# First block's column maximum turned and spread by TensorE; the later ones rearranged between VectorE and ScalarE

### What does this kernel compute?

```python
x = x + gnn(layernorm(x), adj, Wq, Wk, Wv)       # x: 3327 x 256
x = x + moe_ffn(layernorm(x), router_w, w1, b1, w2, b2)

def gnn(n, adjacency, Wq, Wk, Wv):
    q, k, v = n @ Wq.T, n @ Wk.T, n @ Wv.T
    mask = adjacency.T
    scores = where(mask, q @ k.T, -1e30)
    attn = where(mask, softmax(scores, axis=1), 0.0)
    return attn @ v
```

### What was edited?

For the first half (b = 0), TensorE turns `block_max` with four 128 x 128 transposes after the scores of unit 13 and their neighbouring preparation, VectorE reduces the result to four columns, and TensorE spreads them with four more transposes after the scores of unit 14. The VectorE steps `turn_max`, `quarter_max`, `join_max` and `spread_max` of that half are gone. For the later halves ScalarE makes the four small copies (`gather_max`). At the start of an even b, `turn_max` and `quarter_max` go ahead of the shift, and the mask goes ahead of `spread_max`. For the last, narrow half `turn_max` and `quarter_max` move from the end of the half to unit 169, and the copies stand behind that unit's exponentials.

```diff
+            def turn_first_max():
+                pe.wait_ge(block_max_ready, 1)
+                for i in range(4):
+                    mm = pe.transpose(max_ps[:, i * P:(i + 1) * P], block_max[:, i * P:(i + 1) * P], ident[:])
+                mm.then_inc(first_max_turned, 1)
+
+            def spread_first_max():
+                pe.wait_ge(tile_max_ready, 1)
+                for i in range(4):
+                    mm = pe.transpose(shift_ps[:, i * P:(i + 1) * P], tile_max[:, i:i + 1].to_broadcast([P, P]), ident[:])
+                mm.then_inc(max_spread, 1)
...
+                if s == UNITS:
+                    turn_first_max()
+                if s == UNITS + 1:
+                    spread_first_max()
...
+            def gather_max(b):
+
+                n = W // 32
+                act.wait_ge(tile_max_ready, b + 1)
+                for i in range(4):
+                    copy(max_ps[0:32, i * n:(i + 1) * n], tile_max[i * 32:(i + 1) * 32]).then_inc(max_gathered, 1)
...
+                if u == 0 and 1 < b < HALVES:
+                    gather_max(b - 1)
                 if 0 <= s - SHIFT_AT < ALL:
                     exps(s - SHIFT_AT)
+                if u == 0 and b == HALVES:
+                    gather_max(b - 1)
...
+            def first_maximum():
+                dve.wait_ge(first_max_turned, 1)
+                v.tensor_reduce(tile_max[:, 0:4], max_ps[:].rearrange("p (t k) -> p t k", t=4), AX.X, ALU.max) \
+                    .then_inc(tile_max_ready, 1)
...
-                dve.wait_ge(tile_max_ready, b + 1)
-                for i in range(4):
-                    v.tensor_copy(max_ps[0:32, i * n:(i + 1) * n], tile_max[i * 32:(i + 1) * 32]).then_inc(max_gathered, 1)
-                dve.wait_ge(max_gathered, 4 * b + 4)
+                dve.wait_ge(max_gathered, 4 * b)
...
-                shift_first = u == 0 and b % 2 == 0 or b == HALVES and u in (0, 2) or h == 0
+                new_block = u == 0 and b % 2 == 0 and 0 < b < HALVES
+                shift_first = new_block or b == HALVES and u in (0, 2) or h == 0
+                if new_block:
+                    turn_max(b - 1)
+                    quarter_max(b - 1)
                 if shift_here and shift_first:
                     shift(h)
-                if u == 0 and b % 2 == 0 and 0 < b < HALVES:
+                if new_block:
+                    join_max(b - 1)
+                if u == 0 and b == HALVES:
                     turn_max(b - 1)
                     quarter_max(b - 1)
-                    join_max(b - 1)
-                    spread_max(b - 1)
                 if s == UNITS:
 
-                    join_max(0)
-                    spread_max(0)
+                    first_maximum()
                 if s < ALL:
                     mask(s)
+                if new_block:
+                    spread_max(b - 1)
...
-                if u == 12 and b % 2 == 0 and s < ALL:
+                if u == 12 and b % 2 == 0 and 0 < b < WIDE:
                     turn_max(b)
                     quarter_max(b)
```

More of the change, by code:

```diff
@@ L251, in build @@
         tile_max_ready = sem("tile_max_ready")
+        first_max_turned = sem("first_max_turned")
         max_gathered = sem("max_gathered")
@@ L1190, in drop @@
                 dve.wait_ge(shift_copied, half)
-                dve.wait_ge(max_turned, half + 1)
+                dve.wait_ge(max_turned, half)
                 v.tensor_tensor(block_max[:], shift_sb[:], shift_ps[:], ALU.subtract).then_inc(drop_made, 1)
@@ L1253, in keep_max @@
                 if u == UNITS - 1:
-                    at_least(dve, max_turned, b)
+                    if b > 0:
+                        dve.wait_ge(first_max_turned, 1)
+                        at_least(dve, max_turned, b - 1)
                     if b % 2 == 0:
@@ L1281, in _ @@
             statistics(5)
+            def first_maximum():
+                dve.wait_ge(first_max_turned, 1)
+                v.tensor_reduce(tile_max[:, 0:4], max_ps[:].rearrange("p (t k) -> p t k", t=4), AX.X, ALU.max) \
+                    .then_inc(tile_max_ready, 1)
             def turn_max(b):
                 dve.wait_ge(block_max_ready, b + 1)
-                at_least(dve, max_spread, b)
+                dve.wait_ge(max_spread, b)
                 v.transpose(max_ps[:], block_max[:]).then_inc(max_turned, 1)
             def quarter_max(b):
-                dve.wait_ge(max_turned, b + 1)
+                dve.wait_ge(max_turned, b)
                 v.tensor_reduce(tile_max[:], max_ps[:].rearrange("p (c k) -> p c k", k=32), AX.X, ALU.max) \
@@ L1309, in spread_max @@
                 m = n if b < WIDE else n // 2
-                dve.wait_ge(max_joined, 4 * b + 4)
-                at_least(dve, shift_copied, b)
+                dve.wait_ge(max_joined, 4 * b)
+                dve.wait_ge(shift_copied, b)
                 joined = max_ps[:, 4 * n:4 * n + m]
```

### Where does the old version spend its time?

One profiled execution on the slowest core, in us unless ns is written; L12 is line 12 of the kernel. 1 busy time (PEld: TensorE's weight loads), 2 busy tenths in 40 slices (PEclk: granted clock), 3 DMA queues, 4 the chain that ended last, 5 costly groups with the idle time before them and its releaser, 6 DMA issues.

```text
span 699.7 us, 11347 instructions
## 1 busy us (share of the span) xinstructions
PE 687.8 (98%) x3979; PEld 596.2 (85%) x3979; DVE 542.5 (78%) x1061; ACT 341.7 (49%) x636; POOL 338.5 (48%) x304
## 2 busy tenths in 40 slices
PE   8989999999999999999999999999989999999998
PEld 6768788888888888888888878888979999999998
DVE  6988777869697798879888998888888644574745
ACT  4647343544543354443443544443547854565552
POOL 4639585744847365762838556573765400000000
PEclk9999999999999999999999999999999999999999
DMA  8101101120112102111111202012032722222111
GB/s 270 51 15 35 53 23 42 35 89 21 31 49 75 47 20 76 35 46 45 50 46 35 91 19 75 20 61 76 16 126 87 271 91 92 76 91 76 62 46 47
DMA packets 32074, 45.71 MB, mean 65 GB/s; under 512 B 3984, under 2 KB 17040, under 8 KB 32016
## 3 DMA queue, kind: packets, MB, share of 16 engines
q1 hardware_dynamic: 32016, 44.97, 20.2%
HBM read 31.33 MB, written 13.63 MB: 64 GB/s over the span
## 4 chain that ended last, share of the span: by engine, by line
PE 83%; POOL 6%; issue 6%; DVE 4%; ACT 0%; DVEq 0%; POOLq 0%
PE score_ps L629 11%; PE score_ps L631 11%; PE score_ps L630 11%; PE attn_ps L726 8%; PE attn_ps L727 7%; PE attn_ps L731 7%; PE attn_ps L629 5%; PE attn_ps L630 5%; PE attn_ps L631 5%; POOL pT_lo L566 4%; DVE ring L1179 1%; POOL ring L561 1%; PE max_ps L629 1%; PE shift_ps L640 1%; PE max_ps L631 1%
## 5 line engine op out<-in xcount | busy, mean ns | idle before, releaser
L566 POOL TENSOR_TENSOR pT_lo<-ring,pT_hi 128x512 fp32r<-128x512 f32 x163 | 212.9, 1312 | 187.1 <-ACT ring L992 179.6
L991 ACT ACTIVATE pT_hi<-ring 128x512 fp32r<-128x512 f32 x169 | 106.2, 628 | 243.6 <-DVE ring L1325 223.0
L629 PE MATMUL score_ps<-qT_hi,xnT_hi 128*128 128x512 f32 (+1 forms) x470 | 168.3, 358 | 5.8 <-DVE ring L1179 4.8
L1179 DVE SCALAR_TENSOR_TENSOR ring<-edges_sb,score_ps 128x512 f32<-128x512 uint8 x169 | 114.9, 683 | 68.5 <-PE score_ps L631 60.6
L631 PE MATMUL score_ps<-qT_hi,xnT_lo 128*128 128x512 f32 (+1 forms) x470 | 166.6, 354 | 0.0
L630 PE MATMUL score_ps<-qT_lo,xnT_hi 128*128 128x512 f32 (+1 forms) x470 | 165.8, 353 | 0.0
L726 PE MATMUL attn_ps<-pT_hi,xn_hi 128*128 128x512 f32 (+1 forms) x310 | 117.3, 383 | 0.0
L727 PE MATMUL attn_ps<-pT_hi,xn_lo 128*128 128x512 f32 (+1 forms) x310 | 115.1, 376 | 0.0
L629 PEld LDWEIGHTS score_ps<-qT_hi,xnT_hi 128*128 128x128 f32 x470 | 88.6, 188 | 21.4 <-issue 4.6
L992 ACT ACTIVATE ring<-ring 128x512 f32<-128x512 f32 x169 | 104.1, 616 | 0.0
L631 PEld LDWEIGHTS score_ps<-qT_hi,xnT_lo 128*128 128x128 f32 x470 | 88.5, 188 | 13.4
(11 more groups left out here) (210 smaller groups left out, 1137.8 us busy)
## 6 DMA issues: line engine op xcount, KB each, us to landing
edges_sb<-in_edges SPq DMA_DIRECT2D x26, 256.0 KB, 2.7
xhatT_out<-r_sb SPq DMA_DIRECT2D x26, 256.0 KB, 2.3
edges_sb<-in_edges SPq DMA_DIRECT2D x13, 320.0 KB, 2.9
x<-in_x SPq DMA_DIRECT2D x13, 256.0 KB, 2.7
x_out<-x SPq DMA_DIRECT2D x13, 256.0 KB, 2.0
qT_hi<-xhatT_out SPq DMA_DIRECT2D x13, 256.0 KB, 2.7
qT_lo<-xhatT_out SPq DMA_DIRECT2D x13, 256.0 KB, 3.0
ring<-x_out SPq DMA_DIRECT2D x13, 256.0 KB, 5.7
```

The lines of the kernel that those rows point to most:

```text
L566: g.tensor_tensor(pT_lo[:, h % 3], slot(h), pT_hi[:, h % 3], ALU.subtract).then_inc(probs_split, 1)
L629: pe.matmul(out_ps, lhs[0], rhs[0], start=start, stop=False)
L991: a.activation(pT_hi[:, h % 3], slot(h), ACT.Exp, scale=1 / TINY).then_inc(exp_hi_out, 1)
L1179: v.scalar_tensor_tensor(out=slot(s), in0=edges_here, scalar=1.0, in1=score_ps[s % 2][:], op0=ALU.subtract, op1=ALU.add).then_inc(masked, 1)
```

### How long did it take before?

| | |
|---|---|
| time, median of 3 runs | 702.76 us (702.63 to 703.36) |
| profiled execution, its own time | 701.48 us |
| its span in the trace | 699.7 us |
| TensorE matmuls busy (PE) | 687.8 us, 98% |
| VectorE busy (DVE) | 542.5 us, 78% |
| ScalarE busy (ACT) | 341.7 us, 49% |
| GpSimd busy (POOL) | 338.5 us, 48% |
| TensorE in the chain that ended last | 83% |

### Faster or slower?

New time over old: 0.988, so faster.

The kernel takes 694.25 us (694.02 to 694.68) against 702.69 us before, measured on the same chip: ratio 0.988, 95% interval 0.9862 to 0.9897. That is 8.4 us faster. The profiled executions took 701.48 and 694.25 us, so 7.2 us of the gain can be followed through the traces.

What follows compares the result with a forecast made beforehand. The prediction took TensorE to bound the kernel (matmuls busy 98% of the span). Gains of 3.85 and 0.6 us less 0.3 us lost gave 4.15 us off 702.76 us: 698.6 us, range 697.3 to 701.0 us.

Steps and rivals of the forecast that it cites:

- the first boundary: End of the first half: the 3.12 us TensorE pause and 1.65 us of low clock go; net gain about 3.85 us.
- The transposes: Eight added on TensorE at the first half's end: about 1.2 us lost, some 0.3 us taken back for a short wait.
- The second boundary: TensorE's 0.60 us wait for a mask goes, as the mask comes over a microsecond earlier: 0.6 us gained.
- At the boundaries from 100 to 480 us TensorE never waited on VectorE, so copies and reordering bring nothing: Boundaries between 100 and 480 us: no TensorE wait on VectorE, so no gain from copies or reordering.
- The narrow half: Last half, where TensorE already waits 2.0 us on GpSimd's low parts: moved turn, reduction and copies lose 0.3 us.
- The feared loss: Six boundaries: shift 1.4 us later, TensorE waits 0.9 us each, 5.4 us lost, 704.0 us; slower by over 0.2%: chance 0.04.

### Why was the prediction right in its direction and half the size?

The kernel went from 702.69 to 694.25 us, 8.4 us, where 4.15 us (to 698.6 us, with 697.3 to 701.0 as the range) were forecast; it lies below the range. In the two traces the gain is 7.24 us, 3.1 us more than forecast: 0.6 us at the first boundary, 0.3 at the second, 1.4 at the boundaries for which nothing was put down, and 0.8 at a wait ahead of the narrow half that the sum left out.

**Main cause.** At the end of the first half VectorE ran a chain of turn, reduction, copies, small reductions and turn back ahead of one mask, and TensorE stood for 3.12 us for it and then worked at half its clock. With TensorE turning and spreading this one maximum and all else as before, the kernel took 697.78 us against 701.96: 4.2 us, half of the gain. The other half is the later halves: with the copies by ScalarE and the new order there alone it took 698.44 us, 3.5 us less. The two add up to the whole (0.66% and 0.56%, beside 1.20%). Which of them is larger the times do not settle, as their intervals overlap; in the traces it is 4.5 us against 3.0.

**The first boundary: mechanism right, 0.6 us small.** Forecast were 3.12 us of pause plus 1.65 us of low clock, less 0.9 us for eight transposes, about 3.85 us. The traces give 4.46 us. The pause cost 3.28 us: the matmul behind it started 3.51 us after its forerunner, where 0.23 is the steady distance. The low clock cost 1.54 us: with useless products put into the pause, the mask as late as before, the matmuls after it started 0.23 us apart and not 0.43, and that much came back. The transposes were overpriced: the first four fit wholly into a wait that was there, and the next four pushed the following scores from a possible 42.77 to 43.12 us, 0.35 us. The Trainium skill, "TensorE: Matmul & The Clock Gate", section "Part 1: The HAM clock gate", has two levels, 1.2 and 2.4 GHz, and 426.7 and 215.7 ns from one 512-column matmul to the next at them. The traces agree in the low stretch (0.43 us from start to start, fp32) and for the bf16 products at the high level (0.216 us); the fp32 matmuls at the high level start 0.229 us apart, somewhat more.

**The second boundary: right, and 0.3 us small.** A wait of 0.60 us was to go, and 0.93 us were gained. The idle column left out part of it: the first score matmul there started 1.23 us after the last pair of value matmuls began, which should have taken 0.46. With the order alone changed and the copies left on VectorE the same gain came (0.87 us), with the copies alone moved 0.13 us; so here the new order paid, which puts the mask ahead of the turn back, more than the copies.

**"At the boundaries from 100 to 480 us TensorE never waited on VectorE, so copies and reordering bring nothing": this step failed.** The list of waits was empty, but the same matmuls came 1.39 us earlier by 410 us, and just as much with the later halves changed alone. At the first such place, before the change, a matmul at 124.73 us started 0.51 us after its forerunner, at the moment when GpSimd's low part ended, whose shift on VectorE had stood behind four copies and the turn back; after, its operand was 0.7 us early and the distance 0.23 us. With only the copies moved to ScalarE the same 0.39 us came at this place, with only the order changed nothing. The other places were not followed to their causes one by one. A matmul is drawn busy for 0.39 us though the next can start after 0.23, so such pauses hide: from 240 to 280 us, where 0.31 us were gained, TensorE reads as 40.00 us busy of 40. The Trainium skill, "Perfetto Trace Analysis", section "Identifying the Most-Contended Engine", says that the busy share of matmuls is not a good measure of how close a kernel is to its limit, because pipelined instructions look smaller in the trace. This trace agrees that the share misleads, but here by matmuls drawn longer than the distance at which they can follow each other.

**The narrow half: one wait was left out of the sum, and the loss came without its reason.** Before its first scores TensorE waited 0.53 us for a mask, a wait like that of the second boundary, listed beside the 2.0 us for low parts, and 0.83 us were gained there. The moved turn and copies were priced at 0.3 us lost, by later low parts. The lead did shrink by 0.24 us, but TensorE's waits for low parts are 2.0 us before and after, and with the later halves changed alone, the moved turn and copies among them, it shrank by 0.12 us only. That the size fits is luck; no run shows what the lost 0.24 us are.

**Copies and order were judged together as worth nothing beyond the one wait, and they pay together.** The order alone took 0.95 us out of the trace: it removed both listed waits for a mask (0.87 and 0.82 us) and then lost 0.7 us in the narrow half, where VectorE came late with the scaling of the finished sums. The copies alone took 1.19 us, 0.82 of it in the hidden pauses, although VectorE stood 0.84 us waiting for ScalarE at the second boundary. Both together took 2.99 us: a shift fills that wait and leaves 0.25 us of it.

**The feared loss did not come.** The shift standing 1.4 us later at each even boundary could have made TensorE wait for low parts, for 704.0 us. Between 50 and 484 us of the kernel before, the same matmul never loses more than 0.02 us of the lead it had, so no boundary of a wide block shows a loss, neither in the list of waits nor in the starts.

**Moving the mask alone was no substitute.** With all work left on VectorE and only that mask put ahead of the chain, the kernel took 700.92 us against 701.96: TensorE passed one unit more and then stood for 2.33 us at the next, because the following mask came behind the same chain. Whether the scheme of the later halves (copies by ScalarE, mask ahead of the turn back) would have served at the first boundary too, without TensorE's transposes, was not run.

**What stays open.** The timed gain is 1.2 us larger than the 7.2 us of the two traces. The profiled execution of before took 701.48 us, below all of its first four timed ones (702.29 to 703.36), so a low sample was compared with a median; over 38 later executions before ranged from 700.25 to 702.87 us. Two things move it: the first product that reads loaded weights started at 5.69 us in one trace and at 6.35 in another, and executions with a mean granted clock of 0.995 averaged 702.4 us, those with 0.998 701.6 to 701.9. What share each had in the 1.2 us was not separated.

### What carries over to other kernels?

When TensorE is the bound, measure the distance between matmul starts against their steady pitch (0.23 us here) and not the idle column: pauses of 0.1 to 0.4 us at six places added up to about 1.3 us without one line in the list of waits. A short serial chain on another engine costs its pause and then the low clock after it, half as much again here (1.54 us after 3.12). Giving small steps to another engine pays best when something independent is put where the first engine would wait for them: handover and reordering gave 2.14 us when each was made alone and 2.99 together. A forecast loss that comes in the right size still has to be looked up where it was to arise.

### What did the runs show of the hardware that had not been expected?

- A pause of 3.1 us lowered the clock in all four traces that had it, but one of 38 further executions of the kernel before kept a mean granted clock of 1.0, and it was the fastest (700.25 us). With a pause of 2.33 us five of ten executions kept a mean granted clock of 1.0 and averaged 1.4 us less than the other five, about the price of one low stretch.
- Four fp32 128x128 transposes between two groups of scores, whose row reads 0.60 us, delayed the next score matmul by 0.35 us (43.12 us, not 42.77) and the one behind it by 0.43 us (43.43, not 43.00).
- A copy of 32x16 elements costs ScalarE what it costs VectorE: 0.78 us for four against 0.76.
